# Attention on TensorE: odd steps take their products in the opposite order

**Profile.** How to read it: one execution, slowest core, us unless ns; L and a number is a source line. 1 busy time by engine, 2 the same in 40 slices (tenths; PEclk the granted TensorE clock), 3 DMA queues, 4 the chain that set the end, 5 groups by cost and what they waited for, 6 DMA issues and landing times. The chain is left out here.

```text
span 1621.4 us, 27400 instructions
## 1 busy us (share of the span) xinstructions
PE 1478.0 (91%) x9278; PEld 853.8 (53%) x9281; DVE 1179.8 (73%) x2223; ACT 695.0 (43%) x1207; POOL 375.3 (23%) x543
## 2 busy tenths in 40 slices
PE   5999999999999999999999999999986529999995
PEld 3454545455554545455554545444432419778783
DVE  7867787877777787877778776888753656555788
ACT  4654444444444444454444444444431524334221
POOL 1101000101010000001001010100585017557574
PEclk8999999999999999999999999999986669999998
DMA  9100000000000000000000000000011426667322
GB/s 355 72 1 2 2 2 2 2 2 2 2 1 2 1 2 1 2 2 2 2 2 2 2 2 2 2 2 2 28 43 37 125 86 184 176 164 191 107 54 81
DMA packets 111834, 70.79 MB, mean 44 GB/s; under 512 B 32672, under 2 KB 103904, under 8 KB 111712
## 3 DMA queue, kind: packets, MB, share of 16 engines
q1 hardware_dynamic: 103376, 51.98, 11.1%
q0 software_dynamic: 8192, 16.79, 3.7%
q10 hardware_dynamic: 144, 0.39, 0.1%
HBM read 32.70 MB, written 35.65 MB: 42 GB/s over the span
## 5 line engine op out<-in xcount | busy, mean ns | idle before, releaser
L1153 DVE TENSOR_REDUCE part_max<-ps_mx 128x2 f32<-128x256 f32 (+1 forms) x379 | 362.9, 958 | 190.0 <-PE ps_mx L587 119.5
L913 ACT ACTIVATE probs_t<-ps_st 128x1024 f32<-128x1024 f32 (+3 forms) x384 | 311.8, 812 | 419.4 <-PE ps_st L567 373.9
L486 POOL TENSOR_SCALAR_AFFINE_SELECT probs_t<-probs_t 128x256 f32<-128x256 f32 x256 | 113.6, 444 | 1037.3 <-ACT probs_t L913 1037.0
L612 PE MATMUL ps_o<-probs_t,v_two 128*64 128x512 f32 (+3 forms) x1536 | 335.5, 515 | 8.6 <-POOL probs_t L486 8.5
L1223 DVE TENSOR_TENSOR sums<-sums,probs_t 128x1024 f32<-128x1024 f32 (+3 forms) x256 | 218.3, 853 | 38.8 <-POOL probs_t L486 25.8
L567 PE MATMUL ps_st<-q_hi,k_hi 64*128 64x512 f32 (+2 forms) x768 | 174.8, 452 | 1.4 <-DVE part_max L1153 1.4
L567 PEld LDWEIGHTS ps_st<-q_hi,k_hi 64*128 64x128 f32 x768 | 72.0, 184 | 192.6 <-issue 158.8
L612 PEld LDWEIGHTS ps_o<-probs_t,v_two 128*64 128x64 f32 x1536 | 79.3, 136 | 153.2 <-issue 105.5
L583 PE MATMUL ps_mx<-k_hi,q_hi 64*128 64x256 f32 (+1 forms) x758 | 137.2, 358 | 16.7 <-DVE part_max L1153 13.0
L1659 POOL DMA_INDIRECT fetched<-sorted_y,slot x128 | 122.5, 957 | 71.8 <-issue 38.1
L567 PE MATMUL ps_st<-q_lo,k_hi 64*128 64x512 f32 (+2 forms) x768 | 134.4, 346 | 0.0
(11 more groups left out here) (308 smaller groups left out, 2396.9 us busy)
## 6 DMA issues: line engine op xcount, KB each, us to landing
sorted_h<-h_first SPq DMA_DIRECT2D x24, 512.0 KB, 6.3
rows<-sorted_h SPq DMA_DIRECT2D x48, 256.0 KB
sorted_y<-y_rows SPq DMA_DIRECT2D x48, 256.0 KB, 2.5
xs<-in_L_attn_x_BSE SPq DMA_DIRECT2D x4, 512.0 KB, 9.7
inv_row<-inv_parts SPq DMA_DIRECT2D x128, 4.0 KB
raw<-in_L_ffn_gate_w SPq DMA_DIRECT2D x8, 256.0 KB, 3.4
raw<-in_L_ffn_up_w SPq DMA_DIRECT2D x8, 256.0 KB, 3.7
raw<-in_L_ffn_down_w SPq DMA_DIRECT2D x8, 256.0 KB, 4.2
```

The source lines that it names most:

```text
L486: nc.gpsimd.affine_select(out=d, in_=d, compare_op=ALU.is_ge, fill=0.0, base=0, pattern=[[0, 2], [1, P]], channel_multiplier=-1).then_inc( ...
L612: last = mm(ps_o[cols, off:BANK], v_two[:, p // 2 % 2, kb, p % 2, cols], probs_t[:, u % RING, hd, off:BANK], start=(kb == 0), stop=(kb == ...
L913: nc.scalar.activation(probs_t[:, u % RING, :, off:BANK], ps_st[:, u % 2, :, off:BANK], ACT.Exp).then_inc(exp_done, 1)
L1153: nc.vector.tensor_reduce(part_max[:, :, m], banks[:, :, 0:n], AX.X, ALU.max, negate=True).then_inc(max_done, 1)
```

**Timings so far.**

| what | us |
|---|---|
| time, median of 3 runs | 1625.13 (1623.23 to 1625.74) |
| profiled execution, time and span | 1623.1 and 1621.4 |
| TensorE busy from 100 to 600 us, inside the attention | 489.15 of 500.00 |
| VectorE, ScalarE busy in the same 500 us | 377.19, 230.94 |
| TensorE waiting for the split maximum ahead of the transposition of line 595, 100 to 1180 us | 17.8 in 29 waits |
| TensorE waiting for a reduced maximum ahead of the scores, 100 to 1180 us | 5.9 in 19 waits |
| turned scores of 512, 384, 256 columns, start to the start of what follows | 1.05, 0.80, 0.58 |
| V products of 512, 256, 128 columns, the same | 1.01, 0.58, 0.37 |

**Computes.**

```python
q_BSHK = jnp.einsum('BSE,EHK->BSHK', x_BSE, w_q)
k_BMHK = jnp.einsum('BSE,EHK->BSHK', x_BSE, w_k)
v_BMHK = jnp.einsum('BSE,EHK->BSHK', x_BSE, w_v)
logits_BSHM = jnp.einsum('BSHK,BMHK->BSHM', q_BSHK, k_BMHK) / math.sqrt(Kq)
mask = jnp.where(qpos >= mpos, 0.0, -jnp.inf)[None, :, None, :]
probs_BSHM = jax.nn.softmax(logits_BSHM + mask, axis=3)
out_BSHK = jnp.einsum('BSHM,BMHK->BSHK', probs_BSHM, v_BMHK)
return jnp.einsum('BSHK,EHK->BSE', out_BSHK, w_o)
```

**Modification.** In odd steps TensorE takes the V product first, then the full product, the scores for the maximum and the turned scores last; even steps keep their order. The two halves of a maximum over more than 512 keys change places, so that from the fourth row tile on the masked half falls on an even step. ScalarE takes the exponentials of odd steps after the casts and copies, VectorE reduces the maxima of odd steps after the low part and the scaling, and adds weights last.

```diff
@@ -33,7 +33,7 @@
 UNITS = [(ch, kb) for ch in range(CH) for kb in range(CT * (ch + 1))]
 STEPS = len(UNITS)
 MAXIMA = [(t, 0, (t + 1) * P, True) for t in range(CT)] + [
-    m for t in range(CT, TILES) for m in ((t, 0, BANK, False), (t, BANK, (t + 1) * P - BANK, True))]
+    m for t in range(CT, TILES) for m in ((t, BANK, (t + 1) * P - BANK, True), (t, 0, BANK, False))]
 PROJECTIONS = ((KEYS, 0), (QUERIES, 0), (QUERIES, 1), (KEYS, 1))
 PROJECT_AT = (0, 1, 3, 4)
 MAX_TERMS = 1
@@ -572,8 +572,8 @@
 
                     t, c0, n, diagonal = MAXIMA[m]
                     wait(max_done, it * STEPS + m - (it == 0 and 0 < m < STEPS - M_AT))
-                    if m in (0, CT, CT + 1):
-                        wait(hi_done if MAX_TERMS == 1 else qk_ready, it * 4 + {0: 2, CT: 3, CT + 1: 4}[m])
+                    if m in (0, CT):
+                        wait(hi_done if MAX_TERMS == 1 else qk_ready, it * 4 + {0: 2, CT: 4}[m])
                     width = max(n, 2 * P)
                     qs, ks = slice(t * P, (t + 1) * P), slice(c0, c0 + width)
                     terms = ((q_hi[:, par, qs], k_hi[:, par, ks]), (q_hi[:, par, qs], k_lo[:, par, ks]),
@@ -732,15 +732,33 @@
                     closing = r == PAIRS
                     filling = nxt and par == 1
                     v_base = b * (2 * PAIRS) + (r + 1) * 2
-                    for i in range(STEPS):
+
+                    def turned(i):
+
                         if cur:
                             scores_t(it, par, i)
-                        m = i - M_AT
-                        if m >= 0 and nxt:
-                            scores(it + 1, 1 - par, m)
-                        if m < 0 and cur:
-                            scores(it, par, STEPS + m)
-
+
+                    def for_maxima(i):
+
+                        if i >= M_AT and nxt:
+                            scores(it + 1, 1 - par, i - M_AT)
+                        if i < M_AT and cur:
+                            scores(it, par, STEPS + i - M_AT)
+
+                    def times_v(i):
+
+                        if i >= PV_AT and cur:
+                            values(it, p, i - PV_AT, b * (2 * PAIRS) + r // 2 * 4 + 4)
+                        if i < PV_AT and prv:
+                            values(it - 1, (r - 1) % PAIRS, STEPS + i - PV_AT)
+
+                    for i in range(STEPS):
+
+                        if i % 2 == 0:
+                            turned(i)
+                            for_maxima(i)
+                        else:
+                            times_v(i)
 
                         if i == 0 and nxt:
                             if par == 0:
@@ -832,11 +850,11 @@
                             turn_h(1, ps_p)
 
 
-                        v = i - PV_AT
-                        if v >= 0 and cur:
-                            values(it, p, v, b * (2 * PAIRS) + r // 2 * 4 + 4)
-                        if v < 0 and prv:
-                            values(it - 1, (r - 1) % PAIRS, STEPS + v)
+                        if i % 2 == 0:
+                            times_v(i)
+                        else:
+                            for_maxima(i)
+                            turned(i)
                         if i == 2 and prv:
                             if cur:
                                 wait(shift_done, it * CH + 2)
@@ -989,23 +1007,12 @@
                     for i in range(STEPS):
-                        if cur:
+                        if i % 2 == 0 and cur:
                             exponentials(it, i)
...
+                        if i == PV_AT + CT - 1 and cur:
+                            raw_out(it, par, 0)
+                        if i == PV_AT - 1 and prv:
+                            raw_out(it - 1, 1 - par, 1)
                         if nxt and i in PROJECT_AT:
                             high_part(it + 1, 1 - par, PROJECT_AT.index(i))
                         if i == 2 and cur:
...
+                        if i % 2 == 1 and cur:
+                            exponentials(it, i)
...
@@ -1317,6 +1337,14 @@
                     it = b * PAIRS + r
                     par = r % 2
                     closing = r == PAIRS
+
+                    def reduce_maxima(i):
+
+                        if i >= M_AT and nxt:
+                            maxima(it + 1, i - M_AT)
+                        if i < M_AT and cur:
+                            maxima(it, STEPS + i - M_AT)
+
                     for i in range(STEPS):
                         if it == 0 and i < B - 1:
                             means(i + 1)
@@ -1347,19 +1375,10 @@
                             logits_out(LOGIT_PASSES.index(it), 0)
                         if it - 1 in LOGIT_PASSES and i == 0:
                             logits_out(LOGIT_PASSES.index(it - 1), 1)
-                        if i > 0 and cur:
-                            add_weights(it, par, i - 1)
-                        if i == 0 and prv:
-                            add_weights(it - 1, 1 - par, STEPS - 1)
-                        m = i - M_AT
-                        if m >= 0 and nxt:
-                            maxima(it + 1, m)
-                        if m < 0 and cur:
-                            maxima(it, STEPS + m)
+                        if i % 2 == 0:
+                            reduce_maxima(i)
                         if nxt and i in PROJECT_AT:
                             low_part(it + 1, 1 - par, PROJECT_AT.index(i))
-                        if i == M_AT - 1 and cur:
-                            split_max(it, 1)
                         if i == 4 and prv:
                             invert(it - 1, 1)
                         if i == 5 and prv:
@@ -1372,6 +1391,14 @@
                             scale_rows(it - 1, 1 - par, 1)
                         if i == 8 and prv:
                             add_up(it - 1, (r - 1) % PAIRS, 1)
+                        if i % 2 == 1:
+                            reduce_maxima(i)
+                        if i == M_AT - 1 and cur:
+                            split_max(it, 1)
+                        if i > 0 and cur:
+                            add_weights(it, par, i - 1)
+                        if i == 0 and prv:
+                            add_weights(it - 1, 1 - par, STEPS - 1)
                         if i == 10 and closing:
                             finish(b, 1)
                         if i == 11 and cur:
```

More of the change, by code:

```diff
@@ L1026, in one_pass @@
                             ht_high(b * CH + CH, i - 10, ps_p[:])
+                        if i % 2 == 1 and cur:
+                            exponentials(it, i)
+                        if it == 0 and 3 <= i < 3 + TILES:
+                            for b_sq in range(1, B):
+                                squares(b_sq, [t for t in range(TILES) if 3 + ((b_sq - 1) * TILES + t) // 3 == i])
+                        if it == 1 and i == 1:
+                            act.wait_ge(var_done, 2)
+                            nc.scalar.activation(var[:, TILES:ALL], var[:, TILES:ALL], ACT.Sqrt).then_inc(root_done, 1)
+                        if it == STATS_PASS and i >= CT:
+                            squares2(i // TILES, range(i % CT * 2, i % CT * 2 + 2))
+                        if it == ROOT_PASS and i == 1:
+                            act.wait_ge(var_done, 3)
+                            nc.scalar.activation(var[:, 0:PT], var[:, 0:PT], ACT.Sqrt).then_inc(root_done, 1)
+                        if it == ROUTE_PASS and i == 8:
+                            part.exponentials(nc, act, weight)
                         if i == 9 and nxt:
                             shift_out(it + 1, 0)
[L1029 to L1032, removed]
+                        if it == 0 and i in (6, 8):
+                            output_weights_out(i // 2 - 3)
                         if i == 2 and prv:
```

**After the run.** The kernel now needs 3.2% more time.

The changed kernel takes 1676.64 us (1675.89 to 1677.07), the kernel before 1624.18 us in the same comparison: 1.0322 times as long (95% interval 1.0304 to 1.0340), 52 us more. TensorE's busy time fell from 1478.0 to 1451.6 us, while its idle time grew from 143.4 to 222.6 us. The mean granted clock of TensorE was 0.965 of full over the changed kernel's span and 0.961 before, so the clock is not the reason.

What follows compares the result with a forecast made beforehand. TensorE was taken as the limit in the 32 attention passes: 1.3 us a pass returned against 1.9 us more idle, net 0.6 lost, times 32, less ends and overlap: 14 us, thus 1639 us, range 1612 to 1661.

Steps and rivals of the forecast that it cites:

- the direction: Whole kernel: the change was forecast to make it slower, chance 0.68, against 0.23 faster and 0.09 same.
- the size: Whole kernel: a loss of 14 us was forecast, from 0.6 us a pass net, giving 1639 us.
- The chains: Steps 0 to 2 and 5: single-buffer read-outs and the reduction leave TensorE idle 2.5 us a pass, 1.9 more than before.
- the give-back: TensorE in each attention pass: seven fewer changes of array shape, 0.2 us each, return 1.3 us a pass.
- The count: Array-shape changes on TensorE in a pass: 36 to 39 before, 28 to 33 after, some won back by the mask.
- The 5 us taken off for the first and last pass and for overlap: Deduction from 0.6 us a pass times 32, for what first and last pass lack and what overlaps, leaving 14 us.
- The way to the other side: VectorE's low part and reduction overlap more, idle stays near 0.6 us a pass, 1.3 us come through: 1590 us; faster 0.23.

**Why the direction was right and the size was not.**

The main cause: turning steps 1, 3 and 5 puts two V products, or two turned scores, side by side where a chain through one buffer had to be covered, so that TensorE idles at four places in a pass, 0.60, 0.92, 0.29 and 0.60 us by the brackets of the trace, where it idled 0.61 us at one. With these three steps alone turned the kernel took 1679.12 us beside 1624.58, the whole loss; with only steps 7, 9 and 11 turned, and the copy of the V result back in its place on ScalarE, it took 1617.74 beside 1625.5, a small gain.

Point by point:

- **The chains were right, and a little too short.** The forecast was that a projection's read-out takes 2.3 us and that the second projection and the spread of step 5 idle about 0.5 us each; the trace has 0.60 at both. It had the scores of step 2 start 3.5 us after the second projection and idle 1.1 us; they start 3.51 us after it (656.87 to 660.38), with 0.92 us shown as idle. That this wait is the reduction's length behind the low part, and not the array, was shown by cutting that reduction from 2 x 512 to 2 x 128 columns: 1676.64 became 1649.3 us with no instruction of TensorE moved. The wait for the turned maximum was put at 0.4 us and is 0.29. By the brackets that is 2.4 us a pass, 1.8 more than before. But a bracket opens at the recorded end of a product, and a product holds TensorE for less than it is recorded (the group ahead of the scores of step 2 for 0.12 us of 0.28): read from start to start the four waits are about 0.67, 1.08, 0.48 and 0.67 us, together 2.9, and the old one 0.81. So idle time grew by 2.1 us, where 1.9 was forecast.
- **The step that failed is the give-back**: seven changes of array shape fewer, at 0.2 us each, were to return 1.3 us a pass. The size holds only in steps 6 to 11, which won 1.07 us in passes without V projections (six changes fewer, 0.18 each) and 0.81 in passes with them (four fewer, 0.20 each). Steps 0 to 5, with two changes fewer and 0.4 us to be returned, returned nothing: they grew by 2.22 and 2.42 us, no less than the 2.1 us of idle time.
- **Where that went.** In steps 3 and 5 scores and mask now stand between a full product and turned scores: they hold TensorE 0.54 and 0.65 us where they held 0.30 and 0.42, 0.47 us a pass. The count had these as changes, but it set them off against V products side by side at 0.2 us, while a pair of 512 columns saves 0.15 (1.87 us instead of twice 1.01); the trace before already had this, with 0.91 us for a V product ahead of a product of its shape and 0.96 for a row-sum product behind one. In steps 0 to 1 and 4 to 5 what the pair saves lies ahead of a wait for a chain that began with the projection, so it only makes the wait longer: the first product of the pair holds 0.48 us instead of 0.58, and TensorE then idles. And a wait makes the product behind it dearer: the scores of 256 columns after the wait in step 2 hold 0.32 us, where they hold 0.21 behind other scores.
- **The Trainium skill**, TensorEngine Tiling (Array Packing), Key Properties, says that changing the tiling mode drains TensorE. The trace agrees: two V products of 512 columns without a change between them take 1.87 us instead of 2.02. By that rule alone the change gives time back; in steps 6 to 11 it does.
- **The sum.** A plain pass grew by 1.15 us without V projections and by 1.61 with them, not by 0.6. About 0.8 us more over 32 passes is 25 us of the 38 that separate 1676.64 from the 1639 forecast. The 5 us taken off for the first and last pass and for overlap did not come either: from the first projection of the first pass to the last one in the trace the time grew by 47.7 us in 30 passes, and 5 us more grew outside; 3 of these lie in the last pass, from its first turned score to its last V product 47.8 us instead of 44.7, where the V products now wait longer for GpSimd's triangle (18.6 us instead of 8.5). The passes at the ends of a sequence also cost more than a plain one, which the forecast left out: three of them grew by 3.3 to 3.7 us, with waits of the transpositions and the first projection on the low part of the turned input.
- **The way to the other side**, a gain, was that the low part and the reduction overlap more than chained. They do not: both are on VectorE, in order, and in the trace q_lo (658.50) is followed at once by the reduction (659.11).

The loss comes from TensorE's order together with single buffers. The old order on VectorE and ScalarE does not cure it: with TensorE turned and both of them in their old order the kernel took 1814.23 us. That undid both engines at once: the waits of the scores for a reduced maximum fell from 39.9 to 3.1 us in the same stretch, while those for the casts of ScalarE grew. VectorE's order alone, the reduction of step 1 ahead of the low part, was not tried, so it is open how much of the wait before the scores of step 2 it would take back.

Open: the gains of the late steps come to 8 us in the time where the plain passes show some 20; the ends of a sequence and the last pass give back some 12, an estimate from the times of these passes, and the rest is open. What step 1 costs by itself was not isolated: with every odd step but the first turned the kernel took 1686.24 us, because the moved copy then delayed the cast on ScalarE and the granted clock fell to 1.2 GHz for a stretch in nine passes, by some 1.6 us each.

**What to carry to other kernels.**

Placing products of one array shape side by side was worth about 0.2 us for each change of shape that went, but it also takes away the other product that stood between two users of one buffer. List for each single buffer the chain from its writer through the reader back to the next writer (here 2.3 us through a cast and a subtraction), and turn only steps in which the work that stays between is longer. When part of such a change is undone, the order on the reading engines has to be undone with it, instruction by instruction.

**What the runs showed of the hardware.**

The price of a change of shape was not one number: a pair of V products of 512 columns side by side saved 0.15 us, and scores with a mask between a full product and turned scores cost 0.23 to 0.24 us more than between turned scores and a full product. The Trainium skill, Perfetto Trace Analysis, Tensor Engine Instruction, says that TensorE's end times are estimated; that agrees with the wait that shows 0.92 us idle where starts tell 1.08.

The granted clock of TensorE fell in some passes with short waits and not in others. The changed kernel, with brackets of 0.60, 0.92 and 0.29 us of idle time in steps 0 to 3 of a plain pass, kept 2.4 GHz from 44 to 1242 us. With every odd step but the first turned, TensorE idled 0.61 us ahead of the scores of step 2 and 0.70 ahead of the turned maximum; in nine passes the clock fell to 1.2 GHz for a stretch behind these waits, and steps 2 to 3 took 9.42 us or more instead of 7.83; in the other plain passes it stayed at 2.4.
